# Holding the loads of two weight stages behind the low parts of the stage ahead, and moving the bias sums, in a cross-attention kernel

## The chip, the cores and the metric

One Trainium2 chip, all eight cores. Each core computes two of the sixteen batches on its own; no core talks to another. The metric is the device time of one execution in microseconds (us), that of the slowest core; lower is better.

## What is computed

The reference, cut to what matters (16 batches, 512 text rows of 512, 512 context rows of 384, hidden size 512):

```python
def layer_norm(x, gamma, beta):
    mu = jnp.mean(x, axis=-1, keepdims=True)
    var = jnp.mean(jnp.square(x - mu), axis=-1, keepdims=True)
    return (x - mu) * jax.lax.rsqrt(var + EPS) * gamma + beta
text_p = jnp.einsum('bld,dh->blh', H_l, W_text) + b_text
audio_p = jnp.einsum('bsd,dh->bsh', H_a, W_audio) + b_audio
Q = layer_norm(text_p, g1, beta1)
K = layer_norm(audio_p, g2, beta2)
V = audio_p
scores = jnp.einsum('blh,bsh->bls', Q, K) * scale
alpha = jax.nn.softmax(scores, axis=-1)
H_hyper = jnp.einsum('bls,bsh->blh', alpha, V)
H_hyper = jnp.einsum('blh,hk->blk', H_hyper, W_out) + b_out
return layer_norm(H_hyper + H_l, g_out, beta_out)
```

## The kernel before

Every float32 factor is cut in two: a high part, rounded to the type in which TensorE multiplies in one pass (made by ScalarE with a copy or a shift), and a low part, the rest (made by VectorE, which subtracts). A product of two factors is then three matmuls: high by high, high by low, low by high. Inputs come in chunks of 128 rows: three for the context (called audio), four for text.

The stages, in the order in which TensorE runs them:

1. `project_audio(b, k)`: chunk k of batch b's audio projection, four columns c of 128x512 into four banks (S for batch 0, R for batch 1). Each chunk is three groups n = 0, 1, 2: high by high, low input, low weight. The weight `wa` is centred by its row means. `sum_biases` is a product with ones that sums the two bias vectors over partitions into R[3]; VectorE turns it into `b_mean` and the centred bias columns. As R[3] is also the last column's bank of batch 1, that column's chunk 0 waits until `b_mean` is read.
2. `wv_product(k)`: the product of W_audio with W_out, four chunks k, three banks. Its factors are the transposed W_audio (`waT`, in the tile `c_in`) and W_out (`wo`, in the tile `y`; the high and low parts stand in `pT` and `c`).
3. `project_text0`, `project_text1(c)`: the text projections of batch 0 and batch 1, with `sum_squares` (variances, as a product with ones) and `spread` (the inverse deviations laid over all partitions) put in between.
4. Scores, softmax, transposes, context and output products of batch 0, then of batch 1. The last tile of batch 1 is made in two halves, LEFT and RIGHT.

The order on each engine is the order of the code; nothing is scheduled by a tool. Engines meet through semaphores (`wait_ge`). SyncE issues nearly all loads and stores from one queue, in order: audio chunks (`wa`, `cT`, `cT1` for each c), then the pairs `waT`, `wo`, then the pairs `wt`, `xT`, then batch 1's text, then the context rows behind `wait_ge(s_waTlo, KH)`. `s_walo` counts the low parts of `wa`, `s_waThi` and `s_waTlo` the high and low parts of `waT`. Names in the rows are those of tiles, and tiles are used again: `k_raw` is where `wa` lands, `q_raw` where `wt` lands, `probs` where batch 1's columns land, `qT_hi` holds batch 1's context in stage 1, `y` holds `wo`.

For the last tile (`sum_squares_last`), ScalarE squares each half and sums it, makes half of the variance from LEFT and the whole from RIGHT; GpSimd raises it to -0.5 (`rstd1`); VectorE scales and shifts the tile (`finish1`). VectorE's order there is `output_rows_last`, `scale_last` for each half, then `finish1_whole(2)`, the whole third tile, then the two halves of the last.

Of the kernel before, what the change touches and what calls it, by code (L numbers as in the profile page):

```python
# [14 lines left out]
def cross_attention(nc, x_rows, x_cols, ctx_rows, ctx_cols, w_text, w_audio, w_audio_t, w_out, vectors, b_out,  # L15
# [11 lines left out]
    T = ROWS_H // H  # L27
# [18 lines left out]
    with ctx:  # L46
# [3 lines left out]
        def sem(name):  # L50
            return ctx.enter_context(nc.semaphore(name))
# [139 lines left out]
        s_yvar_half, s_yg_last = sem("last_tile_half_var_made"), sem("last_tile_scaled")  # L191
# [8 lines left out]
        def _(sp):  # L200
# [7 lines left out]
            for k in range(KH):  # L208
                sp.dma_start(waT_in[:, k, :], w_audio_t[k * P:(k + 1) * P, :]).then_inc(s_waT_in[k], DMA)
                sp.dma_start(wo_in[:, k, :], w_out[k * P:(k + 1) * P, :]).then_inc(s_wo_in[k], DMA)  # L210
            for c in range(KH):
                sp.dma_start(wt_in[:, c, :], w_text[c * P:(c + 1) * P, :]).then_inc(s_wt[c], DMA)
                sp.dma_start(xT_in[:, c, :], x_cols[0, :, c * L:(c + 1) * L]).then_inc(s_xT0[c], DMA)
# [32 lines left out]
        def _(pe):  # L246
# [219 lines left out]
            project_audio(1, 0, range(KH - 1))  # L466
            project_audio(0, 1, between=biases_summed_first)
            pe.wait_ge(s_bmean, 1)
            project_audio(1, 0, (KH - 1,))
            project_audio(1, 1)  # L470
# [17 lines left out]
            project_text1(1, range(KH - 1))  # L488
            sum_squares(text, 0)
            project_text1(1, (KH - 1,))  # L490
# [46 lines left out]
        def _(act):  # L537
# [106 lines left out]
            def sum_squares_last(n, half):  # L644
                t = T - 1
                act.wait_ge(s_y_last, n + 1)
                nc.scalar.activation(y_squares[:, t, half], y_of[1][:, t, half], ACT.Square,
                                     accum_out=y_ssq[:, t + n:t + n + 1]).then_inc(s_yssq_last, 1)
                act.wait_ge(s_yssq_last, n + 1)
                if n == 0:  # L650
                    nc.scalar.activation(y_var_half[:, :], y_ssq[:, t:t + 1], ACT.Identity, scale=1.0 / H,
                                         bias=consts[:, EPSILON, 0:1]).then_inc(s_yvar_half, 1)
                else:
                    act.wait_ge(s_yvar_half, 1)
                    nc.scalar.activation(y_var[:, t:t + 1], y_ssq[:, t + 1:t + 2], ACT.Identity, scale=1.0 / H,
                                         bias=y_var_half[:, 0:1]).then_inc(s_yvar1, 1)
# [118 lines left out]
        def _(dve):  # L775
# [126 lines left out]

            def finish1(t, columns, made):

                nc.vector.scalar_tensor_tensor(out=y_of[1][:, t, columns], in0=y_scaled[:, t, columns],
                                               scalar=y_rstd[:, t:t + 1], in1=be_psum[:, columns], op0=ALU.mult,
                                               op1=ALU.add).then_inc(made, 1)
# [14 lines left out]
            def first_audio_lo(c):  # L922
                if c == 0:
# [3 lines left out]
                    weight_rest(wa_lo[:, 0, :], wa_in[:, 0, :], 0, wa_hi[:, 0, :], s_wahi, 1, s_walo)  # L927
                else:
# [15 lines left out]
            dve.wait_ge(s_cols, DMA)  # L944
            for i, column in enumerate((BT, BA)):
                nc.vector.reduce_sum(b_sums[:, i:i + 1], cols[:, column, :], AX.X).then_inc(s_bsums, 1)
            first_audio_lo(1)
            dve.wait_ge(s_btotal, 1)
            nc.vector.tensor_scalar(b_mean[:, :], R[3][:, 0:2], -1.0 / H, None, ALU.mult).then_inc(s_bmean, 1)
            dve.wait_ge(s_bmean, 1)  # L950
# [25 lines left out]
            add_squares(audio, 1, (1,))  # L976
            add_biases(text, 0)
            add_squares(text, 0)
            add_squares(audio, 1, (2, 3))
# [61 lines left out]
            scale_last(1, RIGHT)  # L1041
            finish1_whole(2)
# [7 lines left out]
        def _(pool):  # L1050
# [49 lines left out]
            def rstd1(t):  # L1100
                pool.wait_ge(s_yvar1, t + 1)
# [77 lines left out]
```

## Time and profile before

| | |
|---|---|
| median of 2 runs | 141.6 us (141.6 to 141.61) |
| the profiled execution | 141.75 us |
| its slowest core, core 0 | span 139.5 us, mean granted clock 0.820 |
| the other cores | 138.6 to 139.3 us, clock 0.818 to 0.824 |
| TensorE, VectorE, ScalarE, GpSimd busy | 131.5, 91.0, 82.4, 44.2 us |
| DMA | 13.99 MB, mean 100 GB/s |

The span runs from the first to the last instruction of a core. Busy time of TensorE is counted with modelled ends, so it says where the engine worked and not how densely; the start times of its groups say that.

### The profile page before, as it was taken

How to read it: one execution, taken by the hardware profiler on the slowest of the kernel's cores; microseconds unless marked ns; L12 is line 12 of the kernel's file. 1: busy time of each engine (PE TensorE's matmuls, PEld its weight loads, DVE VectorE, ACT ScalarE, POOL GpSimd, SP SyncE). 2: the span in 40 equal slices, each digit the busy share in tenths (PEclk: the TensorE clock that was granted, in tenths of full speed). 3: DMA queues.
4: the chain of work that ended last, by engine and by line, in shares of the span. 5: the costliest groups of instructions: out<-in, count | busy, mean ns of one | idle time of the engine just before them, and what ended most of it. 6: DMA issues, size and time to landing. Idle time of an engine off the chain costs nothing.

```text
span 139.5 us, 1635 instructions; the slowest of 8 cores (138.6 to 139.5 us)
## 1 busy us (share of the span) xinstructions
PE 131.5 (94%) x557; PEld 111.6 (80%) x557; DVE 91.0 (65%) x155; ACT 82.4 (59%) x170; POOL 44.2 (32%) x47
## 2 busy tenths in 40 slices
PE   7899999999999999999999999999999999999910
PEld 7788888888888888888888988888888988888900
DVE  0559947793699892398967669799333584214780
ACT  4488719996799544388562545694663621822540
POOL 2000000004000003943000059999494002675830
PEclk9998888888888888888888888888888888888885
DMA  4999989950000000388100392000003000011133
GB/s 126 196 329 281 315 160 358 370 192 16 0 0 0 0 0 5 46 255 322 54 0 0 65 246 70 0 0 0 0 20 135 0 0 0 0 75 75 75 128 98
DMA packets 6630, 13.99 MB, mean 100 GB/s; under 512 B 864, under 2 KB 1632, under 8 KB 6368
## 3 DMA queue, kind: packets, MB, share of 16 engines
q1 hardware_dynamic: 6480, 13.78, 32.7%
q10 hardware_dynamic: 144, 0.13, 0.5%
q8 instruction: 4, 0.07, 0.2%
q14 instruction: 2, 0.02, 0.0%
HBM read 11.81 MB, written 2.10 MB: 100 GB/s over the span
## 4 chain that ended last, share of the span: by engine, by line
PE 90%; DMA 2%; POOL 1%; issue 1%; ACT 1%; DVE 1%; POOLq 0%; DVEq 0%
PE bank L256 36%; PE bank L283 13%; PE bank L442 12%; PE bank L303 9%; PE bank L366 7%; PE bank L389 3%; PE bank L339 3%; DMA k_raw<-in_w_audio 2%; PE bank L348 2%; POOL probs L1107 1%; PE bank L420 1%; PE bank L323 1%; PE bank L424 1%; PE bank L421 1%; PE bank L326 1%
## 5 line engine op out<-in xcount | busy, mean ns | idle before, releaser
L1069 POOL TENSOR_TENSOR text_rstd<-text_var_eps,consts 128x4 f32<-128x4 f32 x2 | 2.0, 1014 | 38.0 <-ACT text_var_eps L582 38.0
L1069 POOL TENSOR_TENSOR audio_rstd<-audio_var_eps,consts 128x4 f32<-128x4 f32 x2 | 2.9, 1456 | 32.5 <-ACT audio_var_eps L582 32.5
L597 ACT ACTIVATE probs<-bank,s_bias 128x512 f32<-128x512 f32 x8 | 5.5, 685 | 11.2 <-DVE s_bias L843 11.2
L841 DVE TENSOR_REDUCE s_max<-bank 128x1 f32<-128x512 f32 x8 | 5.5, 691 | 8.1 <-PE bank L256 8.1
L779 DVE TENSOR_TENSOR cT_lo<-bank,cT_hi 128x512 fp32r<-128x512 f32 x6 | 4.1, 691 | 8.6 <-ACT cT_hi L539 8.6
L442 PE MATMUL bank<-wv_hi,cT_hi 128*128 128x512 f32 x21 | 9.2, 438 | 0.0
L442 PE MATMUL bank<-wv_lo,cT_hi 128*128 128x512 f32 x21 | 9.1, 433 | 0.0
L442 PE MATMUL bank<-wv_hi,cT_lo 128*128 128x512 f32 x21 | 9.1, 433 | 0.0
L835 DVE SCALAR_TENSOR_TENSOR qT_lo<-q_raw,cols,qT_hi 128x512 fp32r<-128x512 f32 x8 | 8.9, 1148 | 0.0
L539 ACT ACTIVATE cT_hi<-bank 128x512 fp32r<-128x512 f32 x6 | 3.6, 597 | 9.0 <-PE bank L256 7.0
L256 PE MATMUL bank<-pT_hi,c_hi 128*128 128x512 f32 x20 | 8.8, 438 | 0.0
L256 PE MATMUL bank<-pT_hi,c_lo 128*128 128x512 f32 x20 | 8.7, 433 | 0.0
L256 PE MATMUL bank<-pT_lo,c_hi 128*128 128x512 f32 x20 | 8.7, 433 | 0.0
L828 DVE SCALAR_TENSOR_TENSOR q_raw<-q_raw,cols,bank 128x512 f32<-128x512 f32 x8 | 5.6, 740 | 4.7 <-PE bank L348 4.7
L1074 POOL TENSOR_TENSOR c_lo<-c_in,c_hi 128x384 fp32r<-128x384 f32 x8 | 8.3, 1067 | 0.0
L587 ACT ACTIVATE qT_hi<-q_raw,cols 128x512 fp32r<-128x512 f32 x8 | 5.6, 723 | 4.4 <-DVE q_raw L828 4.4
L256 PE MATMUL bank<-kT_hi,qT_hi 128*128 128x512 f32 x16 | 7.1, 445 | 0.0
L256 PE MATMUL bank<-kT_lo,qT_hi 128*128 128x512 f32 x16 | 6.9, 434 | 0.0
L256 PE MATMUL bank<-xT_hi,qT_hi 128*128 128x512 f32 x16 | 6.9, 433 | 0.0
L256 PE MATMUL bank<-kT_hi,qT_lo 128*128 128x512 f32 x16 | 6.9, 433 | 0.0
L256 PE MATMUL bank<-xT_hi,qT_lo 128*128 128x512 f32 x16 | 6.9, 433 | 0.0
L256 PE MATMUL bank<-xT_lo,qT_hi 128*128 128x512 f32 x16 | 6.9, 433 | 0.0
(179 smaller groups left out, 390.0 us busy)
## 6 DMA issues: line engine op xcount, KB each, us to landing
c_in<-in_ctx_rows SPq DMA_DIRECT2D x2, 768.0 KB, 8.6
y<-in_w_out SPq DMA_DIRECT2D x4, 256.0 KB, 7.6
q_raw<-in_w_text SPq DMA_DIRECT2D x4, 256.0 KB, 11.7
xT_in<-in_x_cols SPq DMA_DIRECT2D x4, 256.0 KB, 12.4
probs<-in_x_cols SPq DMA_DIRECT2D x4, 256.0 KB, 11.7
y<-in_x_rows SPq DMA_DIRECT2D x1, 1024.0 KB, 8.6
xT_in<-in_x_rows SPq DMA_DIRECT2D x1, 1024.0 KB, 10.6
out_rows<-y SPq DMA_DIRECT2D x4, 256.0 KB, 2.5
```

The lines of the kernel that those rows point to most:

```text
L256: last = nc.tensor.matmul(psum, l, r, start=(k == 0 and n == 0), stop=(k == chunks - 1 and n == 2))
L283: last = nc.tensor.matmul(audio.banks[b][c][:, :], l, r, start=(k == 0 and n == 0), stop=(k == KD - 1 and n == 2))
L303: last = nc.tensor.matmul(R[c][:, :], l, r, start=(k == 0 and n == 0), stop=(k == KH - 1 and n == 2))
L366: last = nc.tensor.matmul(S[i][:, :], l, r, start=(k == 0 and n == 0), stop=(k == KH - 1 and n == 2))
L442: last = nc.tensor.matmul(R[t][:, :], l, r, start=(k == 0 and n == 0), stop=(k == KD - 1 and n == 2))
L587: nc.scalar.activation(side.hi[b][c], side.raw[b][c], ACT.Identity, bias=cols[:, side.beta, c:c + 1]).then_inc(side.hi_made, 1)
L597: nc.scalar.activation(probs[:, t, :], scores_bank[b][t][:, :], ACT.Exp, scale=SCALE, bias=s_bias[:, t:t + 1], accum_out=p_sum[:, t:t + 1] ...
L828: nc.vector.scalar_tensor_tensor(out=side.raw[b][c], in0=side.raw[b][c], scalar=cols[:, side.g, c:c + 1], in1=side.stats[b][:, :], op0=ALU ...
L835: nc.vector.scalar_tensor_tensor(out=side.lo[b][c], in0=side.raw[b][c], scalar=cols[:, side.beta, c:c + 1], in1=f(side.hi[b][c]), op0=ALU. ...
L841: nc.vector.reduce_max(s_max[:, t:t + 1], scores_bank[b][t][:, :], AX.X).then_inc(s_smax, 1)
L1069: nc.gpsimd.tensor_tensor(side.rstd[:, :], side.var[:, :], consts[:, MINUS_HALF, :], ALU.pow).then_inc(side.rstd_made, 1)
L1074: nc.gpsimd.tensor_tensor(lo, whole, f(hi), ALU.subtract).then_inc(made, 1)
```

## The change

Four edits. The loads of the weight product wait on SyncE: pair 0 for the second low part of `wa`, pair 1 for the third, pair 3 for the first high part of `waT`; each text pair c waits for the low part c + 1 of `waT`. The sums of the biases, on VectorE and on TensorE, move into chunk 0 of batch 1, and that chunk's last column ahead of chunk 1. The sum of squares of batch 0's text comes after the whole of `project_text1(1)`, with VectorE's additions of squares in another order. The whole variance of the last tile is made by VectorE instead of ScalarE, ahead of `finish1_whole(2)`.

```diff
             for k in range(KH):
+                if k == 0:
+                    sp.wait_ge(s_walo, 2)
+                elif k == 1:
+                    sp.wait_ge(s_walo, 3)
+                elif k == 3:
+                    sp.wait_ge(s_waThi, 1)
                 sp.dma_start(waT_in[:, k, :], w_audio_t[k * P:(k + 1) * P, :]).then_inc(s_waT_in[k], DMA)
                 sp.dma_start(wo_in[:, k, :], w_out[k * P:(k + 1) * P, :]).then_inc(s_wo_in[k], DMA)
             for c in range(KH):
+                sp.wait_ge(s_waTlo, c + 1)
                 sp.dma_start(wt_in[:, c, :], w_text[c * P:(c + 1) * P, :]).then_inc(s_wt[c], DMA)
                 sp.dma_start(xT_in[:, c, :], x_cols[0, :, c * L:(c + 1) * L]).then_inc(s_xT0[c], DMA)
...
             project_audio(0, 0)
-            project_audio(1, 0, range(KH - 1))
-            project_audio(0, 1, between=biases_summed_first)
+            project_audio(1, 0, range(KH - 1), between=biases_summed_first)
             pe.wait_ge(s_bmean, 1)
             project_audio(1, 0, (KH - 1,))
+            project_audio(0, 1)
             project_audio(1, 1)
...
-            project_text1(1, range(KH - 1))
+            project_text1(1)
             sum_squares(text, 0)
-            project_text1(1, (KH - 1,))
             project_text1(2, range(KH - 1))
             spread(text, 0)
...
-                act.wait_ge(s_yssq_last, n + 1)
                 if n == 0:
+                    act.wait_ge(s_yssq_last, 1)
                     nc.scalar.activation(y_var_half[:, :], y_ssq[:, t:t + 1], ACT.Identity, scale=1.0 / H,
                                          bias=consts[:, EPSILON, 0:1]).then_inc(s_yvar_half, 1)
-                else:
-                    act.wait_ge(s_yvar_half, 1)
-                    nc.scalar.activation(y_var[:, t:t + 1], y_ssq[:, t + 1:t + 2], ACT.Identity, scale=1.0 / H,
-                                         bias=y_var_half[:, 0:1]).then_inc(s_yvar1, 1)
...
+            def var_last():
+
+                t = T - 1
+                dve.wait_ge(s_yvar_half, 1)
+                dve.wait_ge(s_yssq_last, 2)
+                nc.vector.tensor_scalar(y_var[:, t:t + 1], y_ssq[:, t + 1:t + 2], 1.0 / H, y_var_half[:, 0:1], ALU.mult,
+                                        ALU.add).then_inc(s_yvar_last, 1)
...
                     weight_rest(wa_lo[:, 0, :], wa_in[:, 0, :], 0, wa_hi[:, 0, :], s_wahi, 1, s_walo)
+                    dve.wait_ge(s_cols, DMA)
+                    for i, column in enumerate((BT, BA)):
+                        nc.vector.reduce_sum(b_sums[:, i:i + 1], cols[:, column, :], AX.X).then_inc(s_bsums, 1)
...
             first_audio_lo(0)
-            dve.wait_ge(s_cols, DMA)
-            for i, column in enumerate((BT, BA)):
-                nc.vector.reduce_sum(b_sums[:, i:i + 1], cols[:, column, :], AX.X).then_inc(s_bsums, 1)
-            first_audio_lo(1)
             dve.wait_ge(s_btotal, 1)
             nc.vector.tensor_scalar(b_mean[:, :], R[3][:, 0:2], -1.0 / H, None, ALU.mult).then_inc(s_bmean, 1)
+            first_audio_lo(1)
             dve.wait_ge(s_bmean, 1)
             centre_biases()
...
-            add_squares(audio, 1, (1,))
             add_biases(text, 0)
             add_squares(text, 0)
-            add_squares(audio, 1, (2, 3))
+            add_squares(audio, 1)
...
             scale_last(1, RIGHT)
+            var_last()
             finish1_whole(2)
```

GpSimd's `rstd1` waits for `s_yvar_last` instead of `s_yvar1` for the last tile.

TensorE, from batch 1's chunk 0 (`qT`) to batch 0's chunk 1 (`cT`), before:

```order
L283 MATMUL bank<-qT_hi,wa_hi 128x512 [waits wa_hi_made,cT_hi_of_batch1_made]
L283 MATMUL bank<-qT_hi,wa_hi 128x512 x2
L283 MATMUL bank<-qT_lo,wa_hi 128x512 [waits cT_lo_of_batch1_made]
L283 MATMUL bank<-qT_lo,wa_hi 128x512 x2
L283 MATMUL bank<-qT_hi,wa_lo 128x512 [waits wa_lo_made]
L283 MATMUL bank<-qT_hi,wa_lo 128x512 x2
L283 MATMUL bank<-cT_hi,wa_hi 128x512 [waits wa_hi_made,cT_hi_made]
L283 MATMUL bank<-cT_hi,wa_hi 128x512 x3
L332 MATMUL bank<-b_sums,ones 128x2 [waits bias_sums_of_partitions,cT_lo_made]
L283 MATMUL bank<-cT_lo,wa_hi 128x512 x4
L283 MATMUL bank<-cT_hi,wa_lo 128x512 [waits wa_lo_made]
```

and in the changed kernel:

```order
L291 MATMUL bank<-qT_hi,wa_hi 128x512 [waits wa_hi_made,cT_hi_of_batch1_made]
L291 MATMUL bank<-qT_hi,wa_hi 128x512 x2
L340 MATMUL bank<-b_sums,ones 128x2 [waits bias_sums_of_partitions,cT_lo_of_batch1_made]
L291 MATMUL bank<-qT_lo,wa_hi 128x512 x3
L291 MATMUL bank<-qT_hi,wa_lo 128x512 [waits wa_lo_made]
L291 MATMUL bank<-qT_hi,wa_lo 128x512 x2
L291 MATMUL bank<-qT_hi,wa_hi 128x512 [waits wa_hi_made,cT_hi_of_batch1_made,bias_means]
L291 MATMUL bank<-qT_lo,wa_hi 128x512 [waits cT_lo_of_batch1_made]
L291 MATMUL bank<-qT_hi,wa_lo 128x512 [waits wa_lo_made]
L291 MATMUL bank<-cT_hi,wa_hi 128x512 [waits wa_hi_made,cT_hi_made]
L291 MATMUL bank<-cT_hi,wa_hi 128x512 x3
```

The bias product (`b_sums`) stands behind the first group of chunk 0 instead of behind the first group of chunk 1, and the last column of chunk 0, with its wait for the bias means, ahead of chunk 1.

VectorE over the same stretch, from the first low part of the weight, before:

```order
L784 SCALAR_TENSOR_TENSOR wa_lo<-k_raw,w_mean,wa_hi 128x512 [waits wa_hi_made]
L779 TENSOR_TENSOR qT_lo<-probs,qT_hi 128x512 [waits cT_hi_of_batch1_made]
L946 TENSOR_REDUCE b_sums<-cols 128x1 [waits cols_landed]
L946 TENSOR_REDUCE b_sums<-cols 128x1
L784 SCALAR_TENSOR_TENSOR wa_lo<-k_raw,w_mean,wa_hi 128x512 [waits wa_hi_made]
L779 TENSOR_TENSOR cT_lo<-cT_in,cT_hi 128x512 [waits cT_hi_made]
L779 TENSOR_TENSOR qT_lo<-probs,qT_hi 128x512 [waits cT_hi_of_batch1_made]
L949 TENSOR_SCALAR b_mean<-bank 128x2 [waits bias_sums]
```

and in the changed kernel:

```order
L787 SCALAR_TENSOR_TENSOR wa_lo<-k_raw,w_mean,wa_hi 128x512 [waits wa_hi_made]
L941 TENSOR_REDUCE b_sums<-cols 128x1 [waits cols_landed]
L941 TENSOR_REDUCE b_sums<-cols 128x1
L782 TENSOR_TENSOR qT_lo<-probs,qT_hi 128x512 [waits cT_hi_of_batch1_made]
L959 TENSOR_SCALAR b_mean<-bank 128x2 [waits bias_sums]
L787 SCALAR_TENSOR_TENSOR wa_lo<-k_raw,w_mean,wa_hi 128x512 [waits wa_hi_made]
L782 TENSOR_TENSOR cT_lo<-cT_in,cT_hi 128x512 [waits cT_hi_made]
L782 TENSOR_TENSOR qT_lo<-probs,qT_hi 128x512 [waits cT_hi_of_batch1_made]
```

The sums over the bias columns stand ahead of batch 1's low part of chunk 0, and `b_mean`, which waits for TensorE's bias product, ahead of chunk 1's low parts instead of behind them.

VectorE at the end of the program, the two halves of the last tile, before:

```order
L895 SCALAR_TENSOR_TENSOR xT_in<-bank,p_inv,xT_in 128x256 [waits last_tile_products]
L900 TENSOR_TENSOR probs<-xT_in,bank 128x256 [waits last_tile_summed]
L895 SCALAR_TENSOR_TENSOR xT_in<-bank,p_inv,xT_in 128x256 [waits last_tile_products]
L900 TENSOR_TENSOR probs<-xT_in,bank 128x256 [waits last_tile_summed]
L905 SCALAR_TENSOR_TENSOR xT_in<-probs,y_rstd,bank 128x512 [waits y1_rstd_made]
L905 SCALAR_TENSOR_TENSOR xT_in<-probs,y_rstd,bank 128x256 [waits y1_rstd_made,last_tile_scaled]
L905 SCALAR_TENSOR_TENSOR xT_in<-probs,y_rstd,bank 128x256
```

and in the changed kernel:

```order
L898 SCALAR_TENSOR_TENSOR xT_in<-bank,p_inv,xT_in 128x256 [waits last_tile_products]
L903 TENSOR_TENSOR probs<-xT_in,bank 128x256 [waits last_tile_summed]
L898 SCALAR_TENSOR_TENSOR xT_in<-bank,p_inv,xT_in 128x256 [waits last_tile_products]
L903 TENSOR_TENSOR probs<-xT_in,bank 128x256 [waits last_tile_summed]
L911 TENSOR_SCALAR y_var<-y_ssq,y_var_half 128x1 [waits last_tile_squares_summed,last_tile_half_var_made]
L916 SCALAR_TENSOR_TENSOR xT_in<-probs,y_rstd,bank 128x512 [waits y1_rstd_made]
L916 SCALAR_TENSOR_TENSOR xT_in<-probs,y_rstd,bank 128x256 [waits y1_rstd_made,last_tile_scaled]
L916 SCALAR_TENSOR_TENSOR xT_in<-probs,y_rstd,bank 128x256
```

The variance of the last tile has come ahead of the whole third tile (128x512) and waits for ScalarE's second sum of squares.

## Rows read from the trace of the kernel before

**Rows 1.** The page's chain that ended last, shares by engine

```profile
PE 90%; DMA 2%; POOL 1%; issue 1%; ACT 1%; DVE 1%; POOLq 0%; DVEq 0%
```

**Rows 2.** The list of cores: span and mean granted clock

```profile
core 6: 139.3 us, clock 0.823
```

**Rows 3.** Timeline of TensorE, core 0: start, us, what ran

```profile
9.56 0.90 PE L283 MATMUL bank<-qT_hi,wa_lo 128*128 128x512 f32 x3
...
10.29 1.22 PE L283 MATMUL bank<-cT_hi,wa_hi 128*128 128x512 f32 x4
```

**Rows 4.** Windows of core 0: busy per engine, PEclk, DMA share, GB/s

```profile
10.50:14.00 3.50, 3.50 (x16) 2.93 (x16) 3.21 (x8) 3.11 (x7) 0.00 (x0) 0.81 0.95 285
```

**Rows 5.** Timeline of core 6, around chunk 1

```profile
8.94 0.63 ACT L544 ACTIVATE wa_hi<-k_raw 128x512 fp32r<-128x512 f32 x1 [1.55 <-DMA k_raw<-in_w_audio]
...
9.87 0.96 PE L283 MATMUL bank<-qT_hi,wa_lo 128*128 128x512 f32 x3
...
10.99 0.55 PE L283 MATMUL bank<-cT_hi,wa_hi 128*128 128x512 f32 x1 [0.17 <-ACT cT_hi L539]
```

**Rows 6.** Timeline of core 0, the tail

```profile
133.89 0.19 ACT L647 ACTIVATION_READ_ACCUMULATOR k_squares<-xT_in 128x1 f32 x1
...
133.91 0.74 DVE L905 SCALAR_TENSOR_TENSOR xT_in<-probs,y_rstd,bank 128x512 f32<-128x512 f32 x1
...
134.11 0.29 ACT L655 ACTIVATE y_var<-y_ssq,y_var_half 128x1 f32<-128x1 f32 x1
...
134.48 0.55 POOL L1102 TENSOR_TENSOR y_rstd<-y_var,consts 128x1 f32<-128x1 f32 x1 [1.21 <-ACT y_var L655]
...
135.13 0.87 DVE L905 SCALAR_TENSOR_TENSOR xT_in<-probs,y_rstd,bank 128x256 f32<-128x256 f32 x2 [0.49 <-POOL y_rstd L1102]
...
136.03 0.37 ACTq L771 DMA_DIRECT2D out_rows<-xT_in  x1
```

**Rows 7.** The last half tile's store on core 0, on core 3: KB, landing

```profile
out_rows<-xT_in ACTq DMA_DIRECT2D x1, 128.0 KB, 3.1
...
out_rows<-xT_in ACTq DMA_DIRECT2D x1, 128.0 KB, 2.1
```

**Rows 8.** Timeline of core 0, 9 to 31 us

```profile
9.48 0.75 DVE L784 SCALAR_TENSOR_TENSOR wa_lo<-k_raw,w_mean,wa_hi 128x512 fp32r<-128x512 f32 x1 [1.14 <-ACT wa_hi L547]
...
12.16 0.74 DVE L784 SCALAR_TENSOR_TENSOR wa_lo<-k_raw,w_mean,wa_hi 128x512 fp32r<-128x512 f32 x1
...
20.30 1.26 ACT L613 ACTIVATE k_raw<-bank,bias_cols 128x512 f32<-128x512 f32 x2 [2.96 <-PE bank L283]
...
23.64 0.33 SPq L219 DMA_DIRECT2D c_in<-in_ctx_rows  x1
...
31.00 0.63 ACT L558 ACTIVATE wt_hi<-q_raw 128x512 fp32r<-128x512 f32 x1
```

**Rows 9.** Loads issued at 0.74, 4.96, 5.68, 6.44 us: KB, us to landing

```profile
k_raw<-in_w_audio SPq DMA_DIRECT2D x1, 256.0 KB, 3.0
...
probs<-in_ctx_cols SPq DMA_DIRECT2D x1, 256.0 KB, 7.5
...
c_in<-in_w_audio_t SPq DMA_DIRECT2D x1, 192.0 KB, 7.2
...
y<-in_w_out SPq DMA_DIRECT2D x1, 256.0 KB, 7.4
```

**Rows 10.** Timeline of core 0, sum of text squares and spread

```profile
53.12 1.11 PE L339 MATMUL bank<-ones,q_squares 128*128 128x1 f32 x8
...
54.61 1.02 POOL L1069 TENSOR_TENSOR text_rstd<-text_var_eps,consts 128x4 f32<-128x4 f32 x1 [21.61 <-ACT text_var_eps L582]
...
57.34 0.70 PE L348 MATMUL bank<-ident,text_rstd 128*128 128x128 f32 x4
```

**Rows 11.** The inverse deviation's instructions: ns min/median/max

```profile
L1069 POOL TENSOR_TENSOR audio_rstd<-audio_var_eps,consts x2: 1177/1456/1734, 31.3 to 63.6; 128x4 f32<-128x4 f32 x2
```

**Rows 12.** Groups by form, VectorE, from 60 us on

```profile
L843 DVE TENSOR_SCALAR s_bias<-s_max 128x1 f32<-128x1 f32 x8 | 1.2, 154 | 0.3
```

More of the change, by code:

```diff
@@ L190, in cross_attention @@
             sem("last_tile_products"), sem("last_tile_summed"), sem("last_tile_squares_summed"))
-        s_yvar_half, s_yg_last = sem("last_tile_half_var_made"), sem("last_tile_scaled")
+        s_yvar_half, s_yvar_last, s_yg_last = (
+            sem("last_tile_half_var_made"), sem("last_tile_var_made"), sem("last_tile_scaled"))
         s_yn, s_yg, s_yout = sem("y0_normed"), sem("y0_scaled"), sem("y0_finished")
@@ L1100, in rstd1 @@
             def rstd1(t):
-                pool.wait_ge(s_yvar1, t + 1)
+                if t < T - 1:
+                    pool.wait_ge(s_yvar1, t + 1)
+                else:
+                    pool.wait_ge(s_yvar_last, 1)
                 nc.gpsimd.tensor_tensor(y_rstd[:, t:t + 1], y_var[:, t:t + 1], consts[:, MINUS_HALF, 0:1],
```

## The prediction

> **What bounds the kernel now.** I read the chain of waits first: 90% of the span is TensorE [rows 1]. That leaves three places where an edit can move the end: the ramp before TensorE runs without a gap, any stretch where another engine reaches TensorE late, and the tail after its last product. The slowest core, core 0, has a span of 139.5 us, and core 6 is close behind with 139.3 [rows 2]; the profiled execution took 141.75 us, so 2.25 us lie around the span. It is 0.15 us above the median of 141.6.
>
> The ramp: on core 0 three products of batch 1's chunk 0 start at 9.56 us and batch 0's chunk 1 at 10.29, 0.73 us later, and neither row shows a wait [rows 3]. The granted clock is 0.81 behind 10.5 us [rows 4], so TensorE works dense and at a clock that this change does not touch. Core 6 differs: its second weight chunk arrives later (ScalarE sat idle 1.55 us for it until 8.94), and its chunk 1 starts at 10.99, 1.12 us after the group that started at 9.87 [rows 5]. Against the 0.73 us of core 0 that is a stall of 0.39 us.
>
> The tail: after the last squares are read out (133.89 + 0.19), ScalarE makes the variance (134.11, 0.29 us), GpSimd the power (134.48, 0.55 us), VectorE the last half tile (135.13), and the second of the two last stores goes out at 136.03 [rows 6]. It lands after 3.1 us on core 0 but after 2.1 us on core 3 [rows 7]: that 1.0 us is why core 0 is the slowest, and no edit here reaches it.
>
> **The change part by part.**
>
> Held loads. The four pairs of the weight product were issued from 5.68 us on; now the first waits for the second low part of the audio weight and the second for the third. On core 0 these are made at 10.23 (9.48 + 0.75) and 12.90 us (12.16 + 0.74) [rows 8]. The gain would be that the audio chunks arrive sooner. The row that bears on it: the last audio load, issued at 4.96 us, took 7.5 us, and the first held load behind it, issued at 5.68, 7.2 us [rows 9]. So they land at 12.46 and 12.88, in the order of issue: the later one seems to have stood in line, not to have pushed ahead. I take the gain at 0, between 0 and the 0.39 us of core 6; it cannot be more, as nobody on core 0 waits for chunk 1, and TensorE's first product depends on loads that land before any held one is issued.
>
> The Trainium skill says the same of the mechanism (page "DMA: Bandwidth & Descriptors", section "Queues, rings and completion order"): on each DMA engine the descriptors of one queue are consumed in ring order, so a load behind takes nothing from a load ahead, which speaks against the holding. The same page ("Latency and other measured facts") says that a lighter HBM load makes the fixed cost of a DMA smaller, which speaks for it; by that the audio chunks would land somewhat sooner, and it is my second case below.
>
> What holding costs: the first load of all, on an empty queue, takes 3.0 us [rows 9]. Chunk 0 of the weight product, issued at 10.3, lands at 13.3 to 14, where its second load landed before at 13.84 (6.44 + 7.4). Chunk 1 is issued from 13.0 and lands at 16.0 and 16.9, as a load of 256 KB landed 0.96 us behind the one ahead (12.88, 13.84) [rows 9]; chunk 2 follows at that pace, 0.7 and 0.96 us, and is in at 18.5. ScalarE then needs two roundings of at most 0.63 us and is done near 19.8, against 17.34 before: it had been idle 2.96 us until 20.30, when the audio products come out [rows 8]. A cover of 0.5 us stays there. Behind it come the biases, which TensorE wants only after twelve more products, 3.1 us at the 0.26 us of below; they take 2 us themselves, so over 1 us of cover is left there too. So 0 us; with both covers gone, each microsecond that a load is late costs one. The text loads of chunks 0 to 2 go out behind them at 16 to 19 us and are wanted after 24. The fourth waits for the fourth low part of the transposed weight, made just before 23.64, when the context rows were let go before for the same reason; it lands near 27 and ScalarE takes it up at 31.00 [rows 8]. Behind it queue four loads of batch 1's text and then the context rows, 1.8 MB; at 0.96 us for each 256 KB they are in by 34 us. Their readers stand behind the projection of batch 0's text, 48 products or 12.5 us past that point. Cost 0.
>
> Bias sums and chunk order. The same bias product moves ten products ahead, into batch 1's chunk 0, and the last column's three products move ahead of chunk 1. Nothing is added or removed. What changes is the due time of chunk 1: it has 0.73 us more. On core 0 that is worth 0; on core 6 the stall of 0.39 us is covered whole, whatever the loads do. New is that VectorE waits for the bias product before chunk 1's low parts. The bias product now stands one group of three ahead of those at 9.56, so near 8.85 us, and is done by 9.2, and chunk 1's low part starts at 9.48 because it waits for ScalarE [rows 8]: the new wait is over first on core 0. On a core whose ramp is 0.5 us later the wait costs VectorE up to 0.4 us, under the 0.73 us that chunk 1 has gained. Cost 0.
>
> Text squares. The sum of squares over partitions goes three products later. There are twelve products between its end, 54.23 (53.12 + 1.11), and the spread at 57.34, so 0.26 us each and 0.78 us for three [rows 10]. The inverse deviation, done at 55.63 (54.61 + 1.02), would be done at 56.41, 0.67 us before the weights of the spread are loaded (0.26 us ahead of 57.34). The same form took 1.73 us once [rows 11]: then it is 57.12 and costs 0.1 us. I take 0, bounds 0 and 0.1. VectorE's order of the audio squares costs nothing: their sum is taken over twenty products behind the one of text.
>
> Last variance on VectorE. Removed: 0.29 us of ScalarE. Added: an operation of 128x1, 0.154 us in its nearest row [rows 12]. The squares end at 134.08; with the hop of 0.04 VectorE starts at 134.12 and ends at 134.27, GpSimd at 134.35 (0.08 later, as now behind ScalarE), done 134.90, and VectorE could start at 135.00 instead of 135.13. But the whole-tile operation that ran from 133.91 in the shadow of this chain now stands behind the new one: 134.29 + 0.74 = 135.03. So the gain is 0.10 us, between 0.05 and 0.13, and VectorE is what is late next. The store of that tile goes out 0.37 us later.
>
> The sum on core 0: 141.75 - 0.10 = 141.65. On a core like 6: 139.3 - 0.39 - 0.10 = 138.8. Where core 0's store is not slow, the slowest is core 6 or its neighbours in time and the end moves by 0.1 to 0.5 us; against the median of 141.6 I take 0.2 us: **141.4 us**.
>
> **The rivals.**
> A, the forecast: only the tail and the late core's stall move; 141.1 to 141.7, taken as 141.4. For it speaks that no wait of TensorE shows on core 0.
> B, the slowest core is one with a late second chunk, and lighter traffic brings its loads in as well: the whole 0.39 + 0.10 counts, 141.1, and a little more where the loads of chunk 0 of batch 1 also come sooner: 140.9 to 141.1. Against it: the landings in order of issue.
> C, the tail gives it back: the store of the third tile is issued 0.37 us later, while the two last halves come 0.10 us sooner, so 512 KB leave within 0.9 us instead of 1.35. If the last ones stand behind it, they land up to 0.37 us later less the 0.10: 141.6 to 141.9. It decides if the last landing takes over 0.10 us more than its 3.1 us or 2.1 us. For it: 128 KB took 1.0 us more on core 0 than on core 3, so stores do get in each other's way somewhere [rows 7].
> D, slower: a held load comes too late. Place: the first three pairs of the weight product; ScalarE does them in order and the audio biases stand behind. It decides once the third pair lands over 0.5 us later than my 18.5, and reaches TensorE once it is over 1 us more; each microsecond beyond costs one. On a core whose loads run as late as core 6's it is 1 us nearer. Price 1 to 3 us: 142.6 to 144.6.
> E, nothing moves: 141.6, if the slowest core has its time from the stores alone.
>
> **How the numbers follow.** A 0.46, B 0.18, C 0.18, D 0.07, E 0.11. The range of 140.9 to 142.0 takes in A, B, C and E with their bounds and leaves out D and a little of the edges. About 2%, 2.8 us, is what a measurement of this kernel can tell from no change. Faster by more (under 138.8): 0.01, as no part has such a price. Slower by more (over 144.4): 0.02, the far end of D. Within: 0.97.
>
> **What would show it.** In the profile after: TensorE's chunk 1 of batch 0 starts without a gap on every core; the bias product runs near 9 us at the full clock; ScalarE still waits for TensorE, not for a load, before the first audio bias near 20 us; no TensorE wait at the text spread; the gap between the last squares and the last half tile shrinks from 1.05 us to 0.95, and VectorE has no idle time there. Wrong would be a wait of TensorE on a rounding or low part between 10 and 50 us, audio loads that land over 1 us sooner, or final stores that take over 0.3 us longer on cores where they took 2.1.

## The result, and the profile after

The changed kernel takes 142.7 us (median of 36 runs, 141.75 to 143.58), the kernel before 142.12 us on the same chip (median of 35 runs, 141.34 to 142.95): a ratio of 1.0045, 95% interval 1.0027 to 1.0062. So the change costs 0.58 us by the medians, where the forecast was a gain of 0.2. And 142.12 itself is 0.5 us above the two runs that the forecast started from.

Nearly all cores of the changed kernel's executions had a granted clock of 0.82 (270 of 296 core spans), as had all eight cores of the kernel before in its profile. On the chips of the experiments, most executions had 0.99 on all cores, where the kernel before takes 126.4 to 126.7 us, and the ratios there compare such executions alone.

The profiled execution took 143.01 us. The list of cores gives its spans and clocks (core 6 of before: [rows 2]):

```profile
core 0: 139.6 us, clock 0.826
...
core 3: 140.5 us, clock 0.816
core 4: 139.3 us, clock 0.824
```

Here 143.01 - 140.5 = 2.51 us lie outside the longest span, against 2.25 before. That is not noise of one execution: over the executions of the changed kernel it is 2.51 to 2.66 us, mean 2.59. Over 158 executions of the kernel before in the experiments it is 2.18 to 2.33, mean 2.25.

The chain by engine on the page of the slowest core, which answers to [rows 1]:

```profile
PE 94%; DVE 1%; ACT 0%; DVEq 0%; issue 0%; POOL 0%; POOLq 0%
```

TensorE bounds it as before. On all eight cores, the stretch from the first matmul of the weight product to the last matmul is 108.75 us in both profiles: nothing in the middle moved. What is left is the ramp, the tail, the stores and what lies outside the span.

The ramp on core 0, TensorE's timeline (start, us, what ran), against [rows 3]:

```profile
8.86 0.28 PE L340 MATMUL bank<-b_sums,ones 128*128 128x2 f32 x2
...
11.14 1.07 PE L291 MATMUL bank<-cT_hi,wa_hi 128*128 128x512 f32 x4
```

and the same window as in [rows 4], with the granted clock third from the end:

```profile
10.50:14.00 3.50, 3.50 (x17) 2.92 (x16) 3.31 (x8) 3.15 (x7) 0.00 (x0) 1.00 0.61 185
```

The bias product runs at 8.86 us, and chunk 1 of batch 0 starts without a wait, here and on all eight cores. In this execution core 0 kept the full clock throughout that window. The weight product starts at 24.12 us in the mean of the cores, before at 24.29.

The held loads on core 0: SyncE's issues and ScalarE's roundings, with the idle time before each and what ended it, against [rows 8]:

```profile
10.63 0.33 SPq L216 DMA_DIRECT2D c_in<-in_w_audio_t  x1
...
13.04 0.33 SPq L216 DMA_DIRECT2D c_in<-in_w_audio_t  x1
```

```profile
16.08 0.53 ACT L546 ACTIVATE c_hi<-c_in 128x384 fp32r<-128x384 f32 x1 [1.37 <-DMA c_in<-in_w_audio_t]
17.68 0.63 ACT L546 ACTIVATE pT_hi<-y 128x512 fp32r<-128x512 f32 x1 [1.07 <-DMA y<-in_w_out]
...
19.28 0.63 ACT L546 ACTIVATE pT_hi<-y 128x512 fp32r<-128x512 f32 x1 [0.55 <-DMA y<-in_w_out]
19.81 1.25 ACT L620 ACTIVATE k_raw<-bank,bias_cols 128x512 f32<-128x512 f32 x2
```

ScalarE now waits for loads. It takes up the first audio bias at 19.81 us, right behind the third pair, with no idle time ahead, where it was idle 2.96 us before. On this core the whole cover is used up; over the eight cores 0 to 0.8 us of idle time is left there. At this clock TensorE still waits for nothing.

The text squares on core 0, against [rows 10]:

```profile
53.23 1.11 PE L347 MATMUL bank<-ones,q_squares 128*128 128x1 f32 x8
...
54.72 1.02 POOL L1080 TENSOR_TENSOR text_rstd<-text_var_eps,consts 128x4 f32<-128x4 f32 x1 [22.21 <-ACT text_var_eps L589]
...
56.66 0.70 PE L356 MATMUL bank<-ident,text_rstd 128*128 128x128 f32 x4
```

The power ends at 55.74, 0.66 us before the spread's weights load at 56.40. No wait.

The tail on the slowest core, core 3, against [rows 6]:

```profile
134.33 0.19 ACT L654 ACTIVATION_READ_ACCUMULATOR k_squares<-xT_in 128x1 f32 x1
134.63 0.21 DVE L911 TENSOR_SCALAR y_var<-y_ssq,y_var_half 128x1 f32<-128x1 f32 x1 [0.19 <-ACT k_squares L654]
134.76 1.69 DVE L916 SCALAR_TENSOR_TENSOR xT_in<-probs,y_rstd,bank 128x512 f32<-128x512 f32 x3
134.92 0.55 POOL L1116 TENSOR_TENSOR y_rstd<-y_var,consts 128x1 f32<-128x1 f32 x1 [1.20 <-DVE y_var L911]
135.52 0.33 SPq L240 DMA_DIRECT2D out_rows<-xT_in  x1
136.08 0.33 SPq L249 DMA_DIRECT2D out_rows<-xT_in  x1
136.47 0.37 ACTq L774 DMA_DIRECT2D out_rows<-xT_in  x1
```

From the end of the squares' read-out (134.52) to GpSimd's start (134.92) it is 0.40 us, exactly what it was (134.08 to 134.48, [rows 6]). The variance takes 0.21 us on VectorE and starts 0.11 after the read-out. So this move gains nothing: last product to last issue is 3.32 us, before 3.33. But the whole tile's operation now runs behind the variance, and the third tile's store is issued only 0.56 us ahead of the first half tile's (135.52, 136.08). And the stores of core 4, one of those that are not late for another reason (KB, us to landing), against the 2.1 of core 3 before in [rows 7]:

```profile
out_rows<-xT_in SPq DMA_DIRECT2D x1, 256.0 KB, 2.7
out_rows<-xT_in SPq DMA_DIRECT2D x1, 128.0 KB, 2.6
out_rows<-xT_in ACTq DMA_DIRECT2D x1, 128.0 KB, 2.5
```

The last half takes 0.4 us more. From the last issue to the end of the span it was 2.43 to 2.51 us on six cores of before and 3.05 and 3.47 on two; now it is 2.82 to 3.47 on cores 4 to 7 and 3.94 to 4.25 on cores 0 to 3.

### The profile page after: what moved, and what is told of

It is laid out like the page before. It is cut to its first block, busy times and chain, and to the rows that moved or that the text cites. A ratio compares the mean times of both kernels' runs of the same rounds, so it can differ in the third digit from the quotient of the medians.

```text
span 140.5 us, 1635 instructions; the slowest of 8 cores (139.1 to 140.5 us)
## 1 busy us (share of the span) xinstructions
PE 132.5 (94%) x557; PEld 112.5 (80%) x557; DVE 91.3 (65%) x156; ACT 82.1 (58%) x169; POOL 44.6 (32%) x47
## 4 chain that ended last, share of the span: by engine, by line
PE 94%; DVE 1%; ACT 0%; DVEq 0%; issue 0%; POOL 0%; POOLq 0%
PE bank L264 36%; PE bank L291 13%; PE bank L450 12%; PE bank L311 9%; PE bank L374 7%; PE bank L467 3%; PE bank L397 3%; PE bank L347 3%; PE bank L538 2%; PE bank L356 1%; PE bank L428 1%; DVE xT_in L916 1%; PE bank L334 1%; PE bank L432 1%; PE bank L331 1%; PE bank L330 1%
```

## The experiments

Theory S: the tail's edit costs, because the third tile's store goes out later. Theory H: the holds cost, because the loads come late. The rivals stand in each expectation. Each kernel is the one before with some parts of the change, or the changed one without one part. All results in one table: the median of all executions, in us; the ratio to the kernel before on the same chip; the mean span of the cores at full clock, less that of before in the same comparison (48 to 96 core spans each, standard error of such a mean 0.04 to 0.13 us if the cores count as independent; before is 123.4 to 123.6); the mean time outside the longest span; and from the profile, the start of the weight product to the start of the last matmul, over the cores.

| kernel | us | ratio, 95% interval | core span, us | outside, us | to last matmul, us |
|---|---|---|---|---|---|
| tail only | 127.2 | 1.0049, 1.0016 to 1.0081 | +0.38 | 2.58 | 94.95 to 95.03 |
| changed, without tail | 126.83 | 1.0031, 0.9998 to 1.0064 | +0.32 | 2.26 | 94.89 to 96.06 |
| holds only | 127.66 | 1.0077, 1.0044 to 1.0111 | +0.90 | 2.26 | 95.74 to 96.81 |
| changed, without holds | 126.66 | 0.9988, 0.9959 to 1.0017 | -0.15 | 2.60 | 94.45 to 94.52 |
| late store | 126.92 | 1.0031, 0.9995 to 1.0066 | +0.25 | 2.24 | 94.93 to 95.01 |
| order and text | 125.72 | 0.9926, 0.9900 to 0.9951 | -0.58 | 2.26 | 94.46 to 94.51 |
| holds, product loads | 127.51 | 1.0098, 1.0066 to 1.0130 | +0.97 | 2.26 | 95.50 to 96.63 |
| holds, text loads | 126.56 | 0.9997, 0.9966 to 1.0028 | -0.01 | 2.23 | 94.93 to 94.99 |
| changed | 128.01 | 1.0138, 1.0091 to 1.0185 | +0.86 | 2.60 | 94.78 to 97.00 |
| text only | 125.91 | 0.9985, 0.9958 to 1.0012 | -0.45 | 2.25 | 94.45 to 94.51 |
| earlier holds | 126.34 | 0.9998, 0.9966 to 1.0030 | +0.09 | 2.27 | 94.95 to 95.00 |
| holds and order | 127.67 | 1.0075, 1.0041 to 1.0109 | +0.70 | 2.26 | 95.03 to 96.35 |
| order only | 126.51 | 0.9987, 0.9956 to 1.0017 | -0.18 | 2.25 | 94.93 to 95.03 |
| changed, other chip | 128.29 | 1.0101, 1.0054 to 1.0148 | +0.69 | 2.62 | 94.96 to 96.07 |
| one more semaphore | 126.29 | 1.0004, 0.9968 to 1.0041 | +0.02 | 2.25 | 94.94 to 95.01 |
| tail, no new semaphore | 126.92 | 1.0046, 1.0014 to 1.0079 | +0.36 | 2.60 | 94.93 to 95.01 |
| order, text, one fewer | 126.06 | 0.9983, 0.9947 to 1.0019 | -0.39 | 2.26 | 94.48 to 94.54 |
| spare operation | 126.96 | 1.0043, 1.0012 to 1.0073 | 0.00 | 2.81 | 94.96 to 95.00 |

**The tail alone, and all but the tail.** Edit of the first; the second is the changed kernel with it undone:

```diff
-                else:
-                    act.wait_ge(s_yvar_half, 1)
-                    nc.scalar.activation(y_var[:, t:t + 1], ...).then_inc(s_yvar1, 1)
...
             scale_last(1, RIGHT)
+            var_last()
             finish1_whole(2)
```

> The kernel before with only the last variance moved to VectorE. Theory S (stores): the third tile's store is issued 0.4 us later and stands in the way of the two last halves, whose landing (2.1 to 3.1 us before) grows by 0.5 to 1 us on most cores: 0.4 to 0.7 us slower, ratio about 1.004, the whole of the change's loss. Theory H (held loads): the loss comes from the loads, so this one is within 0.1 us of before. My forecast of the tail, 0.1 us faster, would give a ratio of 0.9993. From the trace of the changed kernel the time from TensorE's last product to the last issue is 3.32 us against 3.33 before, so I expect no gain there.

> The changed kernel with the last variance back on ScalarE; held loads, bias and chunk order, and text order stay. Theory S: the loss is gone, 141.9 to 142.2 us, ratio to before 0.998 to 1.001, and the last halves land in 2.1 to 2.7 us on most cores. Theory H: still 0.5 us slower than before, 1.003 to 1.006.

The tail costs 1.0049, and the span of a core grows by 0.38 us. Its stores on core 0, issues from the timeline and landings:

```profile
119.46 0.33 SPq L233 DMA_DIRECT2D out_rows<-xT_in  x1
120.02 0.33 SPq L242 DMA_DIRECT2D out_rows<-xT_in  x1
120.42 0.37 ACTq L768 DMA_DIRECT2D out_rows<-xT_in  x1
```

```profile
out_rows<-xT_in SPq DMA_DIRECT2D x1, 128.0 KB, 2.5
out_rows<-xT_in ACTq DMA_DIRECT2D x1, 128.0 KB, 2.5
```

**The holds alone, and all but the holds.** Edit of the first:

```diff
             for k in range(KH):
+                if k == 0:
+                    sp.wait_ge(s_walo, 2)
+                elif k == 1:
+                    sp.wait_ge(s_walo, 3)
+                elif k == 3:
+                    sp.wait_ge(s_waThi, 1)
                 sp.dma_start(waT_in[:, k, :], ...)
...
             for c in range(KH):
+                sp.wait_ge(s_waTlo, c + 1)
                 sp.dma_start(wt_in[:, c, :], ...)
```

> The kernel before with only the waits on SyncE ahead of the loads of the weight product and the text. Theory S: within 0.1 us of before, as no engine waits for a held load and the audio loads land in order anyway (chunk 1 by 0.1 us sooner at most). Theory H: 0.4 to 0.7 us slower, with a wait of TensorE or a later start of the weight product in the trace.

> The changed kernel without the waits on SyncE. Theory S: the same as the changed kernel, ratio to before 1.003 to 1.006. Theory H: the loss is gone, ratio 0.998 to 1.001.

The holds cost most of all at this clock: 0.90 us of a core's span. In the changed kernel without them, no wait of TensorE in the middle is over 0.11 us. So both parts cost: the tail alone came out as S expected, the kernel without holds as H did. That this last one is no slower than before, although it has the tail edit, is the gain of order and text, measured below.

**A late store in the kernel before**, and the two kinds of loads apart:

```diff
             for t in range(T - 1):
+                if t == T - 2:
+                    sp.wait_ge(s_yrs1, T)
                 sp.wait_ge(s_yout1, t + 1)
```

> The kernel before with one wait more: the store of batch 1's third output tile waits for the last tile's power, which moves it some 1 us later and adds no instruction to a computing engine. Theory S (the tail edit costs because this store goes out later and the two last half tiles stand behind it): from the last store's issue to the end of the span grows by 0.37 us or more on cores that are not otherwise late (2.45 to 2.8 us or above), the stretch from TensorE's last product to the last issue stays at 3.32 us, ratio 1.003 to 1.006. Rival (the tail edit costs by what VectorE does there): landing stays at 2.45 us, ratio 1.000.

This kernel computes in the tail what the one before does. Its stores on core 1:

```profile
119.64 0.33 SPq L232 DMA_DIRECT2D out_rows<-xT_in  x1
120.22 0.33 SPq L243 DMA_DIRECT2D out_rows<-xT_in  x1
120.61 0.37 ACTq L773 DMA_DIRECT2D out_rows<-xT_in  x1
```

```profile
out_rows<-xT_in SPq DMA_DIRECT2D x1, 128.0 KB, 2.4
out_rows<-xT_in ACTq DMA_DIRECT2D x1, 128.0 KB, 2.4
```

and those of core 1 where only the text loads are held, so with the tail of before:

```profile
119.36 0.33 SPq L233 DMA_DIRECT2D out_rows<-xT_in  x1
120.33 0.33 SPq L242 DMA_DIRECT2D out_rows<-xT_in  x1
120.72 0.37 ACTq L772 DMA_DIRECT2D out_rows<-xT_in  x1
```

```profile
out_rows<-xT_in SPq DMA_DIRECT2D x1, 128.0 KB, 2.0
out_rows<-xT_in ACTq DMA_DIRECT2D x1, 128.0 KB, 2.1
```

With the third tile's store 0.97 us ahead of the next, the last one takes 2.1 us; with it 0.56 or 0.58 us ahead, 2.4 or 2.5. From last issue to end of span it is 2.79 to 2.94 us on the six cores that are not late otherwise, against 2.43 to 2.54; the tail edit alone gives the same 2.8 to 2.9. The mean span of a core grows by 0.25 us, where the tail edit adds 0.38; with the errors of the means these two do not clearly differ, and the interval of this ratio just reaches 1. Theory S holds inside the span. The wait alone adds nothing outside it (2.24), so S is not all of it.

The rows show one thing more. Counted from the issue of the third tile's store, the last half lands after 3.46 us in the tail kernel (120.42 + 2.5 - 119.46), 3.4 in this one (120.61 + 2.4 - 119.64) and 3.46 with the tail of before (120.72 + 2.1 - 119.36). So the last half lands at nearly the same distance from the third tile's store, whatever the lead; when that store goes out late, the end goes with it.

> The order of the audio products with the bias sums, and the order of the text squares, without the holds and without the tail edit. The run without the holds had no wait of TensorE in the middle and 94.5 us from the start of the weight product to the last product, and its stores took 2.9 us. So without the tail edit: 94.5 us again and 2.45 us of landing, ratio 0.995 to 0.998 where the clock is 0.99 and 0.998 to 1.000 where it is 0.81. If the tail edit has no part in the loss (rival), it is the same as the run without the holds, 0.9988.

> The kernel before with the three waits ahead of the weight product's loads alone. Theory H1 (these loads land too late, so ScalarE and VectorE run late through the weight product and TensorE waits there): the whole cost of both holds is here, 0.4 to 1.5 us at a clock of 0.99 (ratio 1.004 to 1.008), and near 0 at 0.81; ScalarE waits for the pairs by 0.5 to 1.8 us each. Rival H2 (the text loads are what comes late): ratio 1.000 here.

> The kernel before with the waits ahead of batch 0's text loads alone. H1: TensorE's waits are those of the kernel before (one of 0.6 us on the text squares at a clock of 0.99), ratio 1.000. H2: TensorE waits on the keys' squares and the raw keys as in the run with all holds, ratio 1.004 to 1.008.

All of the cost of the holds is in the weight product's loads; the text loads cost nothing. ScalarE on core 4 of the kernel that holds the product's loads, and TensorE's waits there (us in total, times, longest):

```profile
18.99 0.53 ACT L545 ACTIVATE c_hi<-c_in 128x384 fp32r<-128x384 f32 x1 [1.71 <-DMA c_in<-in_w_audio_t]
20.06 0.63 ACT L545 ACTIVATE pT_hi<-y 128x512 fp32r<-128x512 f32 x1 [0.55 <-DMA y<-in_w_out]
20.60 1.25 ACT L619 ACTIVATE k_raw<-bank,bias_cols 128x512 f32<-128x512 f32 x2
```

```profile
PE bank L345 <- DVE k_squares L828: 0.6, 1, 0.6
PE bank L345 <- DVE q_squares L828: 0.6, 1, 0.6
```

Where these loads are not held, ScalarE starts that bias at 18.8 to 19.9 us, after idle time, as soon as TensorE has the products ready. Here it starts at 20.60 with no idle time ahead; squares, sums and all that follows on ScalarE and VectorE is late by that, and TensorE waits for the keys' squares. Its sum over them on core 4, here and where only the text loads are held:

```profile
27.35 1.02 PE L345 MATMUL bank<-ones,k_squares 128*128 128x1 f32 x8 [0.63 <-DVE k_squares L828]
```

```profile
26.29 0.94 PE L340 MATMUL bank<-ones,k_squares 128*128 128x1 f32 x8
```

It starts 1.06 us later, and from weight product to last matmul this core takes 1.2 us more (96.17 against 94.96). (The wait on `q_squares` of 0.6 us is there without holds too; the text order removes it.)

Nor does the holding bring ScalarE the audio chunks sooner: its second pass over audio chunks 1 and 2 begins at 8.66 and 11.48 us here in the mean of the cores, at 8.61 and 11.42 where only the text loads are held. The last audio load does land sooner, at 11.99 against 12.40 us in the mean of the cores, but ScalarE, which rounds it, sits idle for it in neither kernel; the other audio loads land within 0.2 us of each other. By the Trainium skill ("DMA: Bandwidth & Descriptors", section "Queues, rings and completion order") each DMA engine takes the descriptors of a queue in ring order. The loads that land within 0.2 us fit that; the 0.4 us of the last one shows that a load behind can still delay the one just ahead of it.

**The changed kernel itself at this clock, text alone, and holds that end sooner.** Edit of the last:

```diff
             for k in range(KH):
+                if k == 0:
+                    sp.wait_ge(s_walo, 1)
+                elif k == 1:
+                    sp.wait_ge(s_walo, 2)
+                elif k == 3:
+                    sp.wait_ge(s_walo, 3)
                 sp.dma_start(waT_in[:, k, :], ...)
```

> The changed kernel itself, with the same interval as its parts. If the parts add up (tail 1.0049, holds 1.0077, order and text 0.9926 at a clock of 0.99), their product is 1.005; landing of the stores 2.8 to 2.9 us on clean cores, and 94.9 to 96 us from the start of the weight product to the last product. If the clock is 0.81 in this run: 1.003 to 1.006, all of it in the landing. Rival (the parts are not independent, the order of chunks gives back what the holds cost): 1.000.

> The kernel before with the order of batch 0's text squares alone. Theory: the wait of 0.6 us on these squares is all that this part removes, so 94.5 us from the start of the weight product to the last product instead of 95.0, ratio 0.996; the rest of the gain of order and text (0.9926 together) is then the order of the audio products, 0.997. Rival: the whole 0.9926 is here and the audio order gives nothing.

> The kernel before with the weight product's loads held as in the change, but each wait released one chunk earlier (by the first, second and third low part of the audio weight), some 2.7 us sooner. If lateness of these loads is the price (theory H1), it shrinks: the third pair lands near 17 us, ScalarE is free again before the audio products come out near 19 us, TensorE's waits are those of the kernel before, ratio 1.000 to 1.002. Rival (holding costs by how the queue is broken up, not by when): 1.008 to 1.010 as with the later release.

With the waits one chunk earlier the holds cost nothing (1.0098 becomes 0.9998). The third pair is in at 17.3 us in the mean of the cores instead of 20.0, and ScalarE waits for TensorE again, as on core 1:

```profile
18.98 1.27 ACT L619 ACTIVATE k_raw<-bank,bias_cols 128x512 f32<-128x512 f32 x2 [1.70 <-PE bank L289]
```

So lateness is the price, not the holding. The text order alone takes 0.45 us off a core's span by removing TensorE's wait for `q_squares`; it is not seen at a clock of 0.82, where TensorE is too slow to wait there. The changed kernel came out at 1.0138, above the product of its parts, and that was the next question.

**Do the parts add?**

> Both holds and the order of the audio products with the bias sums; text order and tail as before. Theory 1, the parts add: holds 1.0077, order 0.994 (0.9926 for order and text over 0.9985 for text), so 1.002. Theory 2, the two work against each other (the order makes VectorE's second low part, which releases the first held load, wait for the bias product): 1.008 to 1.012, with the first held load issued later than the 9.9 to 10.8 us that the holds alone gave.

> The order of the audio products and the bias sums alone. If the parts add: 0.994 to 0.997, the start of the weight product near 22.1 us instead of 22.3 and no wait of TensorE at chunk 1 above 0.4 us. If order and text only gain together: 1.000.

> The changed kernel beside those two, on the same chip. By the product of its parts 1.005; by its direct run at this clock 1.0138. Theory 1 expects 1.004 to 1.009 here (the direct run had six runs only), theory 2 at least 1.010.

They add: tail, holds, order and text measured alone multiply to 1.0049 x 1.0077 x 0.9987 x 0.9985 = 1.0098, against 1.0101 and 1.0138. In core spans, 0.38 + 0.90 - 0.18 - 0.45 = 0.65 us against 0.69 and 0.86. The expectation had been drawn from order and text together at 0.9926, which the last kernel with both (0.9983) and the core spans (-0.58 and -0.39) show to be at the good end; some 0.5 us is the better figure. The first held load is issued at 10.1 to 11.1 us with the order, 9.9 to 10.8 without: a small difference without a price.

**The time outside the span.** It is 2.50 to 2.68 us in every execution with the tail edit, in four kernels, and 2.17 to 2.33 in every other up to there. The edit adds a semaphore, so:

```diff
         s_stored = sem("tiles_stored")
+        s_unused = sem("unused")
```

> The kernel before with one semaphore more, which nothing sets or waits for. In the five profiled runs of kernels with the tail edit the execution is 2.51 to 2.68 us longer than its longest span; in the ten without it, 2.24 to 2.29. The tail edit adds a semaphore. Theory M (a semaphore more costs 0.3 us outside the span): 2.51 or more here, ratio 1.001 to 1.003, landing of the stores unchanged at 2.45. Theory N (the 0.3 us comes with the stores' overlap or the order of instructions): 2.24 to 2.29, ratio 1.000.

> The tail edit with the semaphore that the variances used before, instead of a new one. Theory M: landing 2.8 to 2.9 us as with the tail edit, but 2.24 to 2.29 outside the span, ratio 1.002 to 1.004, below the 1.0049 of the tail edit. Theory N: 2.51 to 2.68 again, ratio 1.005.

> The order of the audio products and of the text squares, and one semaphore fewer than before (the half variance of the last tile counts on the semaphore of the variances). If each semaphore costs, the execution is 1.95 to 2.05 us longer than its longest span and the ratio 0.990 to 0.995; if the cost is a step between this many and one more, 2.24 to 2.29 and 0.993 to 0.997. By the parts alone 0.9972, by both together 0.9926.

It is not the semaphore: one more costs nothing, the tail edit without a new one still shows 2.60, one fewer gives nothing. Then the same VectorE instruction in another place, with the tail as before:

```diff
+            dve.wait_ge(s_cols, DMA)
+            dve.wait_ge(s_wahi, 1)
+            nc.vector.tensor_scalar(spare[:, :], cols[:, BT, 0:1], 1.0 / H, cols[:, BT, 1:2], ALU.mult,
+                                    ALU.add).then_inc(s_spare, 1)
             first_audio_lo(1)
```

> The kernel before with one VectorE operation of 128x1 more, of the same form and with two waits ahead of it as in the tail edit, but in the first chunk, where nobody needs its output; the tail is as before. In every run so far, executions of kernels with the tail edit are 2.50 to 2.68 us longer than their longest span, with a new semaphore or without, and all others 2.17 to 2.32. Theory L (a longer VectorE program costs this 0.3 us outside the span): 2.5 or more here, landing 2.45, ratio 1.002 to 1.003. Theory N (it comes with what the tail does: ScalarE's last instructions gone, or three operations in a row on VectorE): 2.17 to 2.32, ratio 1.000.

The spans stay (0.00 us; last issue to end of span 2.43 to 2.54), yet the ratio is 1.0043: all of it lies outside the span, 2.65 to 2.98 us, mean 2.81. What this kernel and those with the tail edit have in common is one VectorE instruction more, with its waits; it goes with some tenths of a microsecond that no row of the trace shows. By what mechanism is not shown. Of the two numbers, 0.33 for the tail edit and 0.56 here, the difference is open (the tail edit takes an instruction and waits from ScalarE, this one adds a semaphore and a tile), and so is whether this is a step in the program's length.

## Why the prediction was wrong

The failing step is the tail: in place of its term of -0.10 us the runs show +0.7 at full clock (0.38 in the span, 0.33 outside it).

- **Its gain.** The working took the hop as 0.04 us and the operation as 0.154, from a row that gives the mean of eight in another stretch [rows 12]. They are 0.11 and 0.21, and so from read-out to power it is 0.40 us as before. Term 0, not -0.10.
- **What it gives back.** The 0.37 us by which the third tile's store goes out later was in the working and made rival C. Its condition was met on every core: on those not late otherwise the last landing takes 0.4 us more, and the late store alone, without the edit, reproduces it. C was given 0.18, and its mechanism is what happened; its 141.6 to 141.9 us is not, as it had neither the cost outside the span nor the higher median of the kernel before.
- **What it costs outside the span.** 2.25 becomes 2.59 us, +0.34. The working carried these 2.25 us as a constant. No rival had it; the spare instruction shows the effect without the edit.

At a clock of 0.82: 0.34 us outside, and by the medians (142.70 - 2.59) - (142.12 - 2.25) = 0.24 in the spans, where the landing alone would give 0.37 and the interval of the ratio leaves 0.25 us either way. No part was compared at that clock by itself, and 2.25 us is known there from one profile, so that split rests on the profile after and on the equal landings at both clocks.

- **Held loads.** ScalarE was to be done near 19.8 us and is done at 19.9 on core 0 (19.28 + 0.63); a cover of 0.5 us was to stay, and 0 to 0.8 stays. That this is so close is in part luck: the third pair was to be in at 18.5 us and its last load was not rounded before 19.28, with 0.55 us of waiting for it, but only one rounding was left behind it and not two. TensorE does not wait: right at the clock at which it was forecast. But the cover is TensorE's slowness. At 0.99 the audio products are out at 18.8 to 19.9 us, the loads are not sooner, and rival D's mechanism, third pair late and audio biases behind it, costs 0.90 us. "Price 1 to 3 us" was its size.
- **Bias sums and chunk order.** Right: 0 on a core whose chunk 1 is in time, no stall on any core after. The 0.39 us of core 6 was worth nothing to the time, as the slowest core is made by its stores; at full clock the order takes 0.18 us off the mean core, with an interval of the ratio (0.9956 to 1.0017) that does not tell it from nothing.
- **Text squares.** Right at 0.82. At 0.99 the bounds of 0 to +0.1 miss a gain of 0.45: only the sum's own delay was worked out, not who is late with the squares ahead of it.
- **The range.** It was set around 141.6, the median of two runs. 35 runs give 142.12, so even no change would have been outside 140.9 to 142.0. The spread over executions, 1.6 us, was not in the range at all.

The best version is the kernel before with order and text alone: at full clock 0.9926 and, with one semaphore fewer, 0.9983, whose interval reaches 1. At a clock of 0.82 it was not run.

## What to carry to other kernels

An operation that hides in the shadow of a short chain may feed a store; when it is moved behind the chain, look at the landings of the stores that follow, not only at the engines. A load may be held only as late as its reader's cover allows, and a cover made by a slow TensorE is gone when the clock is full: holding one chunk earlier cost nothing, one chunk later 1%. And compare time minus span as well as the span: a part of the cost can lie where no row is.

## What the runs showed of the hardware

- The granted clock goes by pairs of cores: in one execution of the changed kernel, cores 2 to 5 had 0.82 and spans of 139.1 to 139.7 us, cores 0, 1, 6 and 7 had 0.99 and 123.5 to 124.4. One pair at 0.82 makes the whole execution 141.1 to 142.6 us, as the kernel before shows.
- Late stores mostly come in pairs too (0 and 1, 2 and 3, 4 and 5, 6 and 7). From last issue to end of span most pairs take 2.4 to 2.6 us, but in most profiles one or more take 2.7 to 4.0, as cores 4 and 5 of the kernel with held text loads (3.11 and 3.46 us). With the tail edit it is 2.8 to 2.9, on one core 2.4, and 3.2 to 4.3 for the late ones. The pairing is not strict: with one more semaphore, core 0 takes 3.3 us and core 1 2.4. What makes a pair late was not found.
- One more 128x1 operation of 0.20 us on VectorE, of no use to anyone, with its waits, a semaphore and a tile, made the execution 0.56 us longer outside its span. A semaphore alone did nothing (2.25 us).
- A last store of 128 KB landed 2.1 us after its issue when the 256 KB store two ahead of it was issued 1.36 us before it, and 2.4 to 2.5 us when that was 0.96 or 0.97 us before it, on cores that are not late. On one core of the changed kernel at full clock it took 2.0 us at the short distance too; there the 256 KB store itself landed after 2.1 us, not 2.4 to 2.7.
